# An opening load order and a block reload in four pieces, in an attention and expert kernel

### What is the reference?

```python
xn = _layernorm(x)
x = x + attention(xn, Wq, Wk, Wv, Wo) + ffn(xn, router_weight, ...)

# attention
Q, K, V = split_heads(xn @ Wq.T), split_heads(xn @ Wk.T), split_heads(xn @ Wv.T)
S = einsum('bhqd,bhkd->bhqk', Q, K) * scale
P = softmax(where(causal, S, NEG))
out = einsum('bhqk,bhkd->bhqd', P, V) ... @ Wo.T

# ffn
topk_idx, topk_w = _route(xn, router_weight, bias)      # 2 of 8 experts
_mlp = lambda x, gw, uw, dw: silu(x @ gw.T) * (x @ uw.T) @ dw.T
out = sum_e cw[:, e] * _mlp(xn, gate_w[e], up_w[e], down_w[e]) + _mlp(xn, shared...)
```

### What was edited?

In the norm phase the value weights are loaded behind token tile 2 instead of ahead of it. In the attention phase one transfer of a block (2 MB) becomes four (0.5 MB, one for each 128 of the 512 channels), issued in steps s, s+2, s+4 and s+6 in place of s alone. The first of them waits, as the single one did, for the up products; the first product of a unit waits for all four.

```diff
                 def load(i, c):
                     t = U * i + c
-                    if t == 2:
+                    if t == 3:
 
                         for k in range(KC):
                             sp.dma_start(wv_raw[:, k, :], wv[:, k, :]).then_inc(wv_loaded[k], 16)
...
-                def load_xt(unit):
-
-                    wait(sp, up_done, NF * unit)
-                    sp.dma_start(xt[:, :, :, :].bitcast(F32), xt_dram[unit % NTB]
+                def load_xt(unit, k):
+
+                    if k == 0:
+                        wait(sp, up_done, NF * unit)
+                    sp.dma_start(xt[:, :, k, :].bitcast(F32), xt_dram[unit % NTB, :, :, k, :]
                                  ).then_inc(xt_loaded, 16)
...
-                    if s in XT_AT:
-                        load_xt(XT_AT[s])
+                    for k in range(KC):
+
+                        if s - 2 * k in XT_AT:
+                            load_xt(XT_AT[s - 2 * k], k)
...
                     if m == 0:
-                        wait(pe, xt_loaded, 16 * unit)
+                        wait(pe, xt_loaded, 16 * KC * unit)
```

### Where does the old version spend its time?

One profiled execution on the slowest core, in us unless ns is written; L12 is line 12 of the kernel. 1 busy time (PEld: TensorE's weight loads), 2 busy tenths in 40 slices (PEclk: granted clock), 3 DMA queues, 4 the chain that ended last, 5 costly groups with the idle time before them and its releaser, 6 DMA issues. The chain is left out here.

```text
span 1038.8 us, 18854 instructions
## 1 busy us (share of the span) xinstructions
PE 979.6 (94%) x5160; PEld 807.5 (78%) x5161; DVE 725.2 (70%) x1438; ACT 678.5 (65%) x1419; POOL 533.5 (51%) x573
## 2 busy tenths in 40 slices
PE   5999998999899999999999999989889999999994
PEld 4767887787687877877777877767679999999993
DVE  6742344677577788888898888864477777777771
ACT  3333221287688897888887888871167777777771
POOL 0011833578587877876666766751013443444421
PEclk9999999999899999999999999999989999999997
DMA  6979886446577887879868787648899546465432
GB/s 213 338 309 399 283 261 233 146 129 142 121 158 174 161 149 184 191 162 264 253 198 248 203 243 192 186 138 268 310 309 290 96 82 136 83 176 89 78 58 37
DMA packets 131535, 199.69 MB, mean 192 GB/s; under 512 B 58093, under 2 KB 76820, under 8 KB 127860
## 3 DMA queue, kind: packets, MB, share of 16 engines
q1 hardware_dynamic: 121108, 177.88, 58.8%
q0 software_dynamic: 9760, 20.49, 10.8%
q10 hardware_dynamic: 576, 0.26, 0.2%
HBM read 117.11 MB, written 73.08 MB: 183 GB/s over the span
## 5 line engine op out<-in xcount | busy, mean ns | idle before, releaser
L1478 POOL TENSOR_TENSOR prob_lo<-prob,prob_hi 128x512 fp32r<-128x512 f32 (+2 forms) x320 | 329.7, 1048 | 133.4 <-ACT prob_hi L1522 121.9
L1515 ACT ACTIVATE prob<-ps_s 128x512 f32<-128x512 f32 (+3 forms) x384 | 188.1, 490 | 77.7 <-PE ps_s L1759 54.4
L1522 ACT ACTIVATE prob_hi<-prob 128x512 fp32r<-128x512 f32 (+3 forms) x384 | 199.4, 520 | 12.5 <-ACT row_stage L1496 12.5
L1611 DVE CUSTOM_DVE_ANT_0 ps_m<-ps_m,causal 128x384 f32<-128x384 f32 (+3 forms) x256 | 125.5, 497 | 56.7 <-PE ps_m L1730 49.9
L2176 DVE TENSOR_TENSOR rw_lo<-gu_sb,rw_hi 128x704 fp32r<-128x704 f32 x156 | 135.6, 892 | 35.3 <-ACT rw_hi L2108 33.5
L2081 POOL DMA_INDIRECT out<-work,slot_table x39 | 64.6, 1658 | 156.9 <-ACT work L2138 84.3
L2108 ACT ACTIVATE rw_hi<-gu_sb 128x704 fp32r x156 | 123.4, 794 | 32.5 <-issue 21.3
L1754 PE MATMUL ps_s<-qs,ks 97*128 97x512 f32 (+3 forms) x384 | 137.1, 357 | 6.5 <-DMA qs<-max_rows 5.4
L1730 PE MATMUL ps_m<-ks,qs 96*128 96x512 f32 (+3 forms) x384 | 131.8, 343 | 5.5 <-DVE maxima L1611 5.4
L1777 PE MATMUL ps_o<-prob_hi,vs 128*66 128x512 f32 (+3 forms) x384 | 130.7, 340 | 1.3 <-POOL prob_lo L1478 1.3
L1779 PE MATMUL ps_o<-prob_lo,vs 128*66 128x512 f32 (+3 forms) x384 | 130.0, 339 | 0.0
(11 more groups left out here) (208 smaller groups left out, 2349.0 us busy)
## 6 DMA issues: line engine op xcount, KB each, us to landing
xt<-xt_blocks SPq DMA_DIRECT2D x7, 2048.0 KB
v_rows<-work SPq DMA_DIRECT2D x16, 512.0 KB, 3.1
xt_blocks<-xt SPq DMA_DIRECT2D x4, 2048.0 KB, 12.8
qk_hi<-work SPq DMA_DIRECT2D x8, 1024.0 KB, 3.9
qk_lo<-work SPq DMA_DIRECT2D x8, 1024.0 KB, 7.0
qs<-qk_hi SPq DMA_DIRECT2D x64, 128.0 KB
ks<-qk_hi SPq DMA_DIRECT2D x64, 128.0 KB
vs<-v_rows SPq DMA_DIRECT2D x32, 256.0 KB
```

Source lines behind the costliest of these rows:

```text
L1478: nc.gpsimd.tensor_tensor(prob_lo[:, s % NPL, 0:w], prob[:, s % NP, 0:w], prob_hi[:, s % NPH, 0:w].bitcast(F32), ALU.subtract).then_inc(lo ...
L1515: nc.scalar.activation(prob[:, s % NP, 0:w], bank("score", s)[:, 0:w], ACT.Exp, scale=SCALE).then_inc(exp_done, 1)
L1522: nc.scalar.activation(prob_hi[:, s % NPH, 0:w], prob[:, s % NP, 0:w], ACT.Copy).then_inc(hi_ready, 1)
L1611: nc.vector.tensor_tensor_reduce(ps_m[s % NM][:, 0:w], ps_m[s % NM][:, 0:w], causal[:, TBW - w:], 1.0, MASKED, ALU.add, ALU.max, maxima[:, ...
```

### How fast was the old version?

| | before |
|---|---|
| time, median of 3 runs | 1033.79 us (1031.92 to 1034.74) |
| the profiled execution | 1040.53 us, its span 1038.8 us |
| granted TensorE clock, mean | 0.982 |
| TensorE busy (PE) | 979.6 us, 94% |
| VectorE busy (DVE) | 725.2 us, 70% |
| ScalarE busy (ACT) | 678.5 us, 65% |
| GpSimd busy (POOL) | 533.5 us, 51% |
| TensorE idle before its token turns in the norm phase, released by the scaling of VectorE | 11.9 us in 3 waits |
| TensorE idle before the scores in attention, released by the reading back of `max_rows` | 5.4 us in 3 waits, the longest 4.0 us |
| TensorE idle before the row-maxima products, released by VectorE | 5.4 us in 9 waits |
| issues of the block reload (`xt<-xt_blocks`) | 7, at 190.9, 246.1, 323.3, 393.5, 470.3, 539.3 and 613.0 us |
| TensorE busy of 200:300, 300:400, 400:500, 500:600 us | 95.8, 99.4, 97.2, 97.2 us |

### Faster or slower?

Change in run time: -0.3%.

| | before | after |
|---|---|---|
| time, median of 22 runs each on the same chips | 1035.12 us (1028.91 to 1040.0) | 1031.72 us (1027.24 to 1039.15) |
| ratio after to before, 95% interval | | 0.997 (0.9956 to 0.9984) |
| the profiled execution, its span | 1040.53, 1038.8 us | 1032.36, 1030.6 us |
| granted TensorE clock, mean | 0.982 | 0.985 |
| idle TensorE before its token turns | 11.9 us in 3 waits | 7.5 us in 3 waits |

The kernel became 3.1 us faster by the ratio (0.003 of 1035), where 6.8 us had been forecast. The two spans differ by 8.2 us, far more than the medians: the profiled execution of the kernel before was a late one of its own kind, 6.7 us above the median of its first three runs and 5.4 us above that of all 22.

What follows compares the result with a forecast made beforehand. TensorE, busy 94% of the span, was taken to bound the kernel, through its idle time and clock. The sum was 1033.8 - 2.5 (opening) - 4.3 (attention) = 1027 us, predicted as 1027.0 us, range 1022.0 to 1033.0.

Steps and rivals of the forecast that it cites:

- The opening, forecast at 2.5 us: Norm phase start: with tile 2 ahead of the value weights, their low parts end some 2.5 us sooner; term -2.5 us.
- one step half right: Opening: the weights land about 1 us later, but their low parts start as they land.
- The 4.0 us wait behind the reload at 246 us: Attention: four 0.5 MB pieces leave gaps for the small row-maxima write, so TensorE's 4.01 us wait should go.
- The worth of the pieces in attention: Attention: the wait and about 2.5 us of slow clock go, counted at two thirds; term -4.3 us.
- the other reloads: Attention: the reloads other than the one at 246 us cost little, 1.4 us of row-maxima waits.
- The strongest way to the other side: Attention: rows pay 1 to 2 us more, one or two new 4 us waits with slow clock; 1037 us; slower 0.07.

### Why was the prediction right about the opening and wrong about the attention?

The main cause of the measured gain is the opening's order. With the token tile ahead of the value weights, and nothing else changed, the kernel took 1033.4 us where the one before took 1036.8 (ratio 0.9972, interval 0.9952 to 0.9993), and in a second series 1032.7 where the one before took 1035.2 (0.9977, 0.995 to 1.0005). The whole change gave 0.997 (0.9956 to 0.9984) and in the second series 0.9995 (0.9969 to 1.002): no more than the opening alone.

The times alone would not single it out, as the pieces alone, with the old opening, measured 0.9975 (0.9952 to 0.9997). The traces do: the four with the new opening are ahead at TensorE's first product with the weights (9.6 to 10.4 us against 11.8 to 13.2) and on average at the end of the norm phase, while attention is no shorter with pieces than with one transfer.

**The opening, forecast at 2.5 us: right in size, with one step half right.** VectorE works in program order; the statistics of token tile 2 waited 3.77 us for data behind 1 MB of weights, and the scaling of tile 1 and the low parts of the weights stood behind them. With the tile first, TensorE's first product with the weights began at 9.8 us on average in four traces, against 12.5 us in four with the old order, 2.7 us sooner. At the end of the norm phase 2.3 us of it were left (66.5 against 68.8 us). The prediction had the low parts of the weights start as the weights land. In two of the four traces they did not wait for the landing: ScalarE took the weights up at 7.97 and 8.23 us and found all four there. In the other two it waited for one part or more, by 0.31 and 0.70 us, and with 0.70 us TensorE's first product with the weights began latest, at 10.36 us.

**The 4.0 us wait behind the reload at 246 us, forecast to go: it went.** The row maxima are written to DRAM and read back by ScalarE's queue, and the write behind a 2 MB reload was read back 8.9 us later. With the reload in four pieces the read-back followed 6.0 to 6.3 us after the write in three traces, and without any reload 6.0 us, which is the five steps that ScalarE's program puts between the two. The wait there was at most 0.6 us. The Trainium skill, "DMA: Bandwidth & Descriptors", section "Queues, rings and completion order", says that each DMA engine takes turns between the queues that have work, a packet at a time; by that rule a small write of another queue should not have to wait for the whole of a large transfer ahead of it. The four traces with one transfer agree in part: the read-back followed the write by 6.0, 6.4, 6.6 and 8.9 us, so the write held nothing up in one and delayed its read-back by 2.9 us in another.

The prediction looked at the write above all, and took the 6 us of the read-back as its ordinary price. It was not: the read-back took 5.7 to 6.2 us until the scores in the four traces with one transfer, and at most 4.4 us without any reload. The reload held up the read-back in all four, the write in three.

**The worth of the pieces in attention, forecast at 4.3 us: wrong, and this is the step that failed.** The prediction took two thirds of what one trace showed at one place (4.0 us of wait, and slow clock that it put at 2.5 us where the rows give 3.4) and held that the other reloads, whose waits came to 1.4 us in that trace, stay cheap in pieces. Two things stood in its place.
- The wait was smaller as a rule. In the four traces with one transfer it was 4.0, 2.1, 1.1 and 2.2 us; only the first, which the prediction read, had 3.4 us of slow clock behind it, two had 1.7 us, and one had none. That trace came from an execution of 1040.5 us, 6.7 us above the median.
- The pieces made new waits. SyncE issues in program order and is behind its program there, so pieces meant to be two steps apart left 1.3 us apart, close to the row write of another head or between it and its read-back. Behind the reload at about 535 us the wait was 1.6, 1.8 and 2.2 us in the three traces with pieces, against 0.3, 1.1, 1.0 and 0.3 us in the four with one transfer; at about 335 us it was 0.8, 1.5 and 1.6 us against none. In the two traces of the whole change the one at 552 us took 1.7 us of clock with it, in the one of the pieces alone none. Against that stands one more wait that went, behind the last reload: 1.1, 1.1, 0.9 and 1.1 us with one transfer, none with pieces.

Together they cancel: attention took 528.4 us on average in the four traces with one transfer (526.9 to 530.4) and 528.9 us in the three with pieces (525.3 to 531.1). With the time lost to slow clock in attention taken out, it is 525.4 against 525.2 us. The waits for the row maxima were 4.5 us against 4.1 us. With the reload left out altogether attention took 523.3 us and the kernel was 0.9952 (0.993 to 0.9974) of the one before. So a burden of the reload is real, about 5 us; cutting the reload in four moved the waits to other heads instead of taking them away.

**What stays open.** The pieces alone, with the old opening, measured 0.9975 (0.9952 to 0.9997), which is a gain just clear of zero. Over the opening they showed none. The two do not contradict each other within their intervals, but a gain of about 1 us from the pieces is neither shown nor ruled out. That the late issue of the pieces makes the new waits is argued from the order of the lines in three traces and not shown; pieces spaced in time were not tried. The traces also show that at 552 us the write was no slower with pieces (6.7 to 6.8 us until its read-back was issued, 6.6 to 7.2 with one transfer) and the read-back was (5.1 to 5.6 us until the scores against 3.4 to 4.4). Whether smaller packets have a part in it is open too: the core's DMA engines took 138143 packets with pieces in the profile after and 131535 before, for the same 199.69 MB.

**The strongest way to the other side**, new waits that follow the pieces and a slow clock behind them, is the one that came, with 1.6 to 2.2 us for one wait instead of 4, and not enough to outweigh the opening. That each row would pay 1 to 2 us more did not come: for most heads the read-back followed the write as soon as without any reload.

### What carries over to other kernels?

Before pricing a wait from one trace, look at how far that execution stood from the median: here it was 6.7 us above the median known then, as much as the whole forecast of 6.8 us, and the wait it showed was twice that of the next trace. A large transfer that holds up small ones is not cured by pieces in a queue that issues in order and is behind: find in the trace when each piece would really be issued, and what small transfer then stands next to it, its way back as well as its way out. In a pipeline's opening, ask for each load what stands behind its consumer in program order, since a tile wanted third can hold up work on the first.

### What did the runs show of the hardware?

- TensorE's slow clock moves between executions of one kernel. The stretch from the end of the norm phase to attention took 99.8 us in five traces and 101.4 us in three; the three with 101.4 us had a clock of about 0.5 for 3 to 4 us at 68 to 74 us. All three had the old opening. The fourth with the old opening and the four with the new one had none there. At 166 to 174 us three traces with the new opening and one with the old had a slow stretch, for 1.7 us each; that last one had both. So the 1.6 us that the first trace of the whole change seemed to win between norm phase and attention it gave back at once. Whether the opening's order has a part in where the stretch falls is not shown. The Trainium skill, "TensorE: Matmul & The Clock Gate", section "What's actually happening", calls the number of slow matmuls at a kernel's start run-variable. The granted clock is 1.00 in the first 60 us of all eight traces, so no run here shows that; what varied here are slow stretches in the middle.
- A write of 4 KB from ScalarE's queue could be read back only 8.9 us later behind a 2 MB load, in one trace of four; the first head's was read back after 3.6 us. The read-back of 4 KB took 5.7 to 6.2 us until its use behind that load and at most 4.4 us for the same head with no load. For most heads the 5.5 to 6.3 us between write and read-back are steps of ScalarE's program and tell only that the write was no slower.
- Idle TensorE of 1.75 to 2.23 us was followed by a clock near 0.5 that took 1.6 to 1.7 us, in four cases; after idle of 1.64 us and less in these waits no slow clock followed.
- Runs of one kernel spread by about 11 us (1028.9 to 1040.0 in 22 runs of the kernel before), so differences of 3 us need some twenty runs of each (an estimate: the 22 runs before and the 22 after gave an interval of 2.9 us).
